# Attention scores from a stack of three pairs of parts on interleaved rows instead of four on blocks of rows

### What does this kernel compute?

```python
h = jnp.maximum(_layernorm(x, axis=-1), 0.0)
q = (h @ Wq.T).reshape(b, n, 12, 32)
k = (h @ Wk.T).reshape(b, n, 12, 32)
v = (h @ Wv.T + bv).reshape(b, n, 12, 32)
scores = jnp.einsum('bqhd,bkhd->bhqk', q, k) * 384 ** -0.5 + 2 * adj[:, None]
p = softmax(scores)                       # over k
out = jnp.einsum('bhqk,bkhd->bqhd', p, v).reshape(b, n, 384)
x = x + out @ Wo.T + bo
```

### What was edited?

Of the four pairs of parts three are kept, and the pair low times low is left out. `qk_parts` gets three pairs (q, k) side by side: (high, high), (low, high), (high, low). ScalarE writes each high part twice, so a pair is one run of 2 KB on each partition. Three copies put them into `qk_stack`, now 96 rows, where row 3i+d holds pair d of feature i.

```diff
-SPREAD_DMAS = P // D
+TERMS = 3
+SPREAD_DMAS = TERMS
...
-        qk_parts = sb("qk_parts", [P, 2 * 2, NODES], F32R)
-        qk_stack = sb("qk_stack", [P, 2, HPC, 2, NODES], F32R)
+        qk_parts = sb("qk_parts", [P, TERMS, 2, NODES], F32R)
+        qk_stack = sb("qk_stack", [TERMS * D, 2, HPC, 2, NODES], F32R)
...
-                for d in range(P // D):
-                    q_part, k_part = d % 2, 2 + d // 2
-                    sp.dma_start(qk_stack[d * D:(d + 1) * D, c % 2, :, :, :].bitcast(F32),
-                                 qk_parts[:, q_part:k_part + 1:k_part - q_part, :].bitcast(F32))\
-                        .then_inc(spread[c % 2].sem, 16)
+                for d in range(TERMS):
+                    sp.dma_start(qk_stack[d:TERMS * D:TERMS, c % 2, :, :, :].bitcast(F32),
+                                 qk_parts[:, d, :, :].bitcast(F32)).then_inc(spread[c % 2].sem, 16)
...
-                    act.activation(qk_parts[:, 0, :], tile[:, 0:NODES], ACT.Copy, scale=0.5 * float(H) ** -0.5)
-                    act.activation(qk_parts[:, 2, :], tile[:, NODES:2 * NODES], ACT.Copy).then_inc(proj_hi.sem, 1)
+                    for d in (0, 2):
+                        act.activation(qk_parts[:, d, 0, :], tile[:, 0:NODES], ACT.Copy, scale=0.5 * float(H) ** -0.5)
+                    for d in (1, 0):
+                        ins = act.activation(qk_parts[:, d, 1, :], tile[:, NODES:2 * NODES], ACT.Copy)
+                    ins.then_inc(proj_hi.sem, 1)
...
-                    dve.scalar_tensor_tensor(out=qk_parts[:, 1, :], in0=tile[:, 0:NODES],
-                                             scalar=0.5 * float(H) ** -0.5, in1=qk_parts[:, 0, :].bitcast(F32),
+                    dve.scalar_tensor_tensor(out=qk_parts[:, 1, 0, :], in0=tile[:, 0:NODES],
+                                             scalar=0.5 * float(H) ** -0.5, in1=qk_parts[:, 0, 0, :].bitcast(F32),
                                              op0=ALU.mult, op1=ALU.subtract)
-                    dve.tensor_tensor(qk_parts[:, 3, :], tile[:, NODES:2 * NODES], qk_parts[:, 2, :].bitcast(F32),
+                    dve.tensor_tensor(qk_parts[:, 2, 1, :], tile[:, NODES:2 * NODES], qk_parts[:, 0, 1, :].bitcast(F32),
                                       ALU.subtract).then_inc(proj_free.sem, 1)
```

### Where does the old version spend its time?

One profiled execution on the slowest core, in us unless ns is written; L12 is line 12 of the kernel. 1 busy time (PEld: TensorE's weight loads), 2 busy tenths in 40 slices (PEclk: granted clock), 3 DMA queues, 4 the chain that ended last, 5 costly groups with the idle time before them and its releaser, 6 DMA issues.

```text
span 1863.2 us, 48174 instructions
## 1 busy us (share of the span) xinstructions
PE 1837.3 (99%) x14158; PEld 1745.1 (94%) x14158; DVE 1613.0 (87%) x5290; ACT 1323.8 (71%) x3755; POOL 557.2 (30%) x841
## 2 busy tenths in 40 slices
PE   9999999999999999999999999999999999999987
PEld 8999999999999999999999999999999999999986
DVE  5788888998888998888999888999888999888875
ACT  3286776777777777777787677777677777776676
POOL 2322222333322333232333222333222233223210
PEclk9999999999999999999999999999999999999998
DMA  6256755555765555765555765554774555775554
GB/s 209 46 71 106 111 87 88 80 91 94 110 91 84 83 91 91 110 94 80 86 91 88 110 99 76 89 91 84 110 107 72 88 91 86 105 108 80 71 74 63
DMA packets 146007, 171.56 MB, mean 92 GB/s; under 512 B 9393, under 2 KB 132273, under 8 KB 145841
## 3 DMA queue, kind: packets, MB, share of 16 engines
q1 hardware_dynamic: 145968, 171.09, 58.7%
HBM read 57.80 MB, written 12.58 MB: 38 GB/s over the span
## 4 chain that ended last, share of the span: by engine, by line
PE 92%; DVE 3%; DMA 2%; ACT 2%; issue 1%; SPq 0%; POOL 0%; DVEq 0%; ACTq 0%
PE ps_bank L947 63%; PE ps_bank L1076 9%; PE ps_bank L1033 7%; PE ps_bank L1088 5%; PE ps_bank L1066 5%; PE ps_bank L991 2%; DMA qk_stack<-qk_parts 1%; PE ps_bank L1040 1%; PE ps_bank L976 1%; ACT prob L704 1%; DVE neg_t L896 0%; SPq L508 0%; ACT prob L713 0%; DMA prob_t<-in_w 0%; ACT prob_t L724 0%
## 5 line engine op out<-in xcount | busy, mean ns | idle before, releaser
L713 ACT ACTIVATE prob<-prob,row_scale 128x256 f32<-128x256 f32 x768 | 343.8, 503 | 153.0 <-DVE row_scale L917 153.0
L704 ACT ACTIVATE prob<-neg_t,neg_max 128x256 f32<-128x256 f32 x768 | 382.9, 503 | 65.5 <-PE ps_bank L1076 37.8
L896 DVE CUSTOM_DVE_ANT_0 neg_t<-ps_bank,adj_c 128x256 f32<-128x256 f32 x768 | 292.5, 419 | 79.4 <-PE ps_bank L1066 63.2
L724 ACT ACTIVATE prob_t<-ps_bank 128x512 f32<-128x512 f32 x384 | 224.6, 596 | 92.4 <-PE ps_bank L1076 83.8
L904 DVE TENSOR_REDUCE any_t<-neg_t 128x2 f32<-128x512 f32 x384 | 258.7, 675 | 0.1
L1076 PE MATMUL ps_bank<-ident,prob 128*128 128x128 f32 x1536 | 216.9, 273 | 8.2 <-ACT prob L713 5.0
L1076 PEld LDWEIGHTS ps_bank<-ident,prob 128*128 128x128 f32 x1536 | 178.9, 141 | 18.0 <-issue 6.8
L664 ACT ACTIVATE g_hi<-ps_bank 128x512 fp32r<-128x512 f32 x192 | 114.2, 595 | 99.2 <-PE ps_bank L947 99.2
L590 POOL TENSOR_TENSOR acc<-x,vecs 128x384 f32<-128x384 f32 x64 | 63.7, 1016 | 394.4 <-DMA out<-acc 394.4
L607 POOL TENSOR_TENSOR h_lin_lo<-h_lin,h_lin_hi 128x384 fp32r<-128x384 f32 x128 | 121.2, 947 | 160.6 <-ACT h_lin_hi L677 160.6
L947 PE MATMUL ps_bank<-hT_hi,w_hi_left 128*128 128x256 f32 x576 | 167.4, 291 | 0.8 <-issue 0.4
(11 more groups left out here) (126 smaller groups left out, 5761.1 us busy)
## 6 DMA issues: line engine op xcount, KB each, us to landing
qk_stack<-qk_parts SPq DMA_DIRECT2D x384, 256.0 KB, 6.8
x_in<-in_x SPq DMA_DIRECT2D x32, 384.0 KB, 7.7
x<-in_x SPq DMA_DIRECT2D x32, 384.0 KB, 3.8
out<-acc SPq DMA_DIRECT2D x32, 384.0 KB, 6.0
adj_tr<-in_adj_t SPq DMA_DIRECT2D x32, 256.0 KB, 6.6
adj_n<-in_adj SPq DMA_DIRECT2D x32, 256.0 KB, 8.3
adj_c<-in_adj SPq DMA_DIRECT2D x32, 256.0 KB, 8.2
weight_room<-in_w SPq DMA_DIRECT2D x4, 576.0 KB, 4.9
```

The costliest lines, as they stand in the source:

```text
L704: ins = act.activation(prob[:, k % PROB_BUFS, i, :], neg_t[:, k % 2, i, :], ACT.Exp, bias=neg_max[:, col:col + 1], scale=-1.0, accum_out=r ...
L713: ins = act.activation(prob[:, k % PROB_BUFS, i, :], prob[:, k % PROB_BUFS, i, :], ACT.Copy, scale=row_scale[:, col:col + 1])
L724: act.activation(prob_t[:, :, 2 * pr:2 * pr + 2, qb * P:(qb + 1) * P], banks[BANK[step]][:, :].rearrange("p (a b m) -> p a b m", a=NB, b=2 ...
L896: ins = dve.tensor_tensor_reduce(neg_t[:, k % 2, i, :], banks[BANK[step]][:, i * NODES:(i + 1) * NODES], adj_c[:, qb, :], -2.0, BIG, ALU.a ...
```

### What were the times without the change?

| | |
|---|---|
| time, median of 3 runs | 1861.12 us (1860.26 to 1861.5) |
| the profiled execution, its own time | 1864.89 us |
| span in its trace | 1863.2 us |
| granted TensorE clock, mean | 0.996 of full |
| TensorE busy | 1837.3 us, 99% |
| VectorE busy | 1613.0 us, 87% |
| ScalarE busy | 1323.8 us, 71% |
| GpSimd busy | 557.2 us, 30% |
| DMA packets, bytes | 146007, 171.56 MB |
| copies `qk_stack<-qk_parts` | 384 of 256 KB, median 6.8 us from issue to landing |

### What happened to the run time?

Run time went up by 0.65%.

The changed kernel takes 1873.7 us, median of 6 runs (1873.02 to 1875.55), beside 1861.31 us for the kernel before in the same runs: a ratio of 1.0065, 95% interval 1.0055 to 1.0076. It is 12 us slower, where 3 us faster was forecast.

What follows compares the result with a forecast made beforehand. It took TensorE to bound the loop, which gives nothing, and the copies' chain of waits the drain: 4.3 us less 0.6 and about 0.6 makes 3 us off 1861.1, or 1858 us, range 1852 to 1865.

Steps and rivals of the forecast that it cites:

- A product over 96 rows should take as long as one over 128: TensorE's score product in the loop: streams the same 256 columns, no product is removed, so no time change.
- I expect that slack to swallow both: Loop: ScalarE's 1.7 us of writes a graph, beside 15 us idle, and VectorE's subtractions 0.56 us later cost nothing.
- strongest way to the other side: Loop: ScalarE's and VectorE's later finish delays a bank 0.3 us, 28 rounds, 8.4 us; 1866.5 us; chance of slower 0.21.
- TensorE is busy for the whole of the loop, so the loop gives nothing: Loop: TensorE busy throughout each 400 us stretch; the change frees only DMA time and loads ScalarE, so no gain.
- Each of two stacks in the drain 2.1 us shorter, 3 us off the end: Drain: three copies save 2.7 us a stack, two writes return 0.56; net 2.1, about 3 us off in all.
- 4.3 us of shorter copies: Drain: net gain for two stacks at 2.1 us each, before 0.6 and about 0.6 us are taken off.

### Why was the prediction wrong?

The change cost 12 us (1873.7 us against 1861.3 us, ratio 1.0065), and it was forecast to win 3 us. The main cause is the loop. Matched product by product, a round of 55.65 us became 0.33 us longer, 9.0 us over all 28 rounds. Two parts of the change caused that, and each costs time without the other: the score product over 96 rows, and ScalarE's two more writes of the high parts.

**"A product over 96 rows should take as long as one over 128": failed, the larger half.** The product itself keeps its median of 282 ns. But 0.18 us a round was lost in small steps, most of them of 2 to 7 ns, on the score products and on products between and behind them: the 18 products of the first q and k projection took 2.120 us instead of 2.043. With the score product put back to 128 rows (32 of them zero) and all else left changed, the time fell to a ratio of 1.0037, and the projection to 2.043 us. With 96 rows, but ScalarE's extra writes undone, it stayed at 2.120 us and the kernel at 1.0021. The median weight load of a score product took 190 ns in every trace with 96 rows and 188 in every one with 128. The Trainium skill's page "TensorE: Matmul & The Clock Gate", section "Step-by-step: what each phase is for", says of the weight load that "row count K doesn't matter here"; the traces differ from that by these 2 ns. What carries the effect to products many steps later, the weight load or something else in the 96-row product, was not taken apart.

**"I expect that slack to swallow both": failed, the other half.** ScalarE did have 15 us of idle time in a round, but not where it mattered. For chunk 2 its two more writes come shortly before its write of `h_lin_hi`, the high part of an operand of the graph layers; GpSimd, which waits for that, started 0.5 us later; a VectorE operation of two columns with both inputs in SBUF lasted until GpSimd had ended, 0.65 us instead of 0.21; and 0.3 us of that reached `hT_lo`, which VectorE writes a few steps later and for which TensorE then waited 0.15 us. The extra writes alone, added to the kernel before and read by nobody, made the round 0.158 us longer and the time 1.0036 times that of the kernel before. Halving that one GpSimd operation took the wait away while ScalarE stayed late. The prediction's strongest way to the other side was such a wait, 0.3 us in each of 28 rounds, 8.4 us. The kind of wait was right. That 8.4 lies near the 9.0 us measured is luck: the wait is worth half of it, and the other half came from the 96 rows, which that rival did not have.

**TensorE is busy for the whole of the loop, so the loop gives nothing: the reading behind both.** That the loop is bound by TensorE was right. But busy was 400 of 400 us in both kernels, since the modelled end of a matmul covers a wait of 0.15 us and a slightly slower pace. A full TensorE is not a shield: it means that every nanosecond that a product loses counts.

**Each of two stacks in the drain 2.1 us shorter, 3 us off the end: failed.** The copies did land faster, by more than forecast (a median of 3.7 us instead of 6.8), and vanished from the chain. But from the first to the third of the last graph's stacks it took 24.5 us before and, with the new copies and at the same full clock, 24.0 us: 0.5 us won for both, with ScalarE's extra writes or without them. In the changed kernel itself it took 25.6 us, with the clock at its lower level for a part (mean 0.93). The term was sized by how long the copies took and not by how long they were waited for. The kernel before had, in its last 64 us, this among ScalarE's waits (us, times, longest us):

```profile
ACT qk_parts L695 <- DMA qk_stack<-qk_parts: 2.1, 2, 1.3
```

So 2.1 us of waits for both stacks, and not 4.3 us of shorter copies, was the sum to start from. With only the three copies left of the change the kernel took 1863.6 us beside 1862.3, ratio 1.0008 (0.9998 to 1.0017): no gain from them.

Of the 12.4 us between the medians 9.0 are in the loop. The two profiled executions differ by 10.6 us, and the drain has 1.5 of that. From trace to trace the drain differs by 3.6 us, and most of this goes with the granted clock. It was 141.4 to 143.1 us long where the mean clock in it was 0.95, and 139.4 to 139.9 us where it was 0.96 to 0.98. Among those at 0.95 the kernel before has the shortest, 141.4 us, and the three with ScalarE's extra writes have 142.5 to 143.1. So with these writes the drain lost 1.1 to 1.7 us at a like clock, where it was forecast to win 3. This is a reading of single traces, and no run was made for the drain alone. The 1.8 us by which the medians lie further apart than the two profiled executions stay open.

### To carry to other kernels

Where TensorE is full, compare the starts of the same products in two traces and not busy shares: a loss of 0.3 us a round was invisible in the shares here and made 9 us over the loop. Slack counts only between an operation and the one that waits for it, so follow an engine's added work through every engine that waits for it, GpSimd's hold on VectorE included. Size a gain by the wait that ends on the transfer, not by the transfer. And before two drains are compared, look at the granted clock in each.

### What was not expected of the hardware?

- Score products over 96 rows slowed 128-row products around them: 113.5 ns became 117.8 ns for each of 18 products of 256 columns (2.043 and 2.120 us), repeated in every round, and gone with 32 rows of zeros added. The like products of the other two chunks ran at 117.8 ns already before the change, so there are two paces, and what ran before has a part in which one holds.
- A VectorE operation on 2 columns lasted 0.65 us because a GpSimd operation of 0.87 us ran beside it; in all seven traces the two ended within 0.02 us of each other at this place.
- The two effects nearly add: 0.187 us a round with the 96 rows alone, 0.158 us with the writes alone, 0.326 us together.
